# A recurrent cell scan: decayed state written by VectorE straight into the PSUM accumulator

**Profiler page.** One profiled execution on the slowest core, in us unless ns is written; L12 is line 12 of the kernel. 1 busy time (PEld: TensorE's weight loads), 2 busy tenths in 40 slices (PEclk: granted clock), 3 DMA queues, 4 the chain that ended last, 5 costly groups with the idle time before them and its releaser, 6 DMA issues. The chain is left out here.

```text
span 3268.0 us, 54826 instructions
## 1 busy us (share of the span) xinstructions
PE 2381.4 (73%) x20202; PEld 1671.8 (51%) x20202; DVE 1980.5 (61%) x4546; ACT 1063.3 (33%) x1939; POOL 998.2 (31%) x1651
## 2 busy tenths in 40 slices
PE   4599999999995869999987749960256278740454
PEld 2477666766664536666655537740144155520343
DVE  4588888888886456676634565649522266559321
ACT  3222222222222325555543326730122056620222
POOL 1344444444442121111100040000266465300465
PEclk9799999999996879999988858975565579865676
DMA  1644444444441000000000000010255100010453
GB/s 56 139 91 90 92 90 92 91 91 91 90 83 41 10 1 2 2 2 2 2 9 7 8 7 4 4 53 0 67 103 99 44 4 4 4 52 0 103 106 65
DMA packets 229199, 155.29 MB, mean 48 GB/s; under 512 B 119456, under 2 KB 219088, under 8 KB 224848
## 3 DMA queue, kind: packets, MB, share of 16 engines
q1 hardware_dynamic: 203600, 135.06, 18.5%
q0 software_dynamic: 16896, 12.60, 2.9%
q10 hardware_dynamic: 8448, 4.20, 0.4%
HBM read 127.56 MB, written 23.21 MB: 46 GB/s over the span
## 5 line engine op out<-in xcount | busy, mean ns | idle before, releaser
L2283 POOL TENSOR_TENSOR cell1s_keep<-cell1s_S,cell1s_gate 128x256 f32<-128x256 f32 x512 | 315.3, 616 | 499.2 <-DVE cell1s_decay L2308 499.2
L2354 ACT ACTIVATE cell1s_psU<-cell1s_psP 128x256 f32<-128x256 f32 x512 | 188.4, 368 | 721.1 <-PE cell1s_psP L2377 721.1
L2377 PE MATMUL cell1s_psP<-cell_dm,cell_lhs 116*128 116x128 f32 x2048 | 364.1, 300 | 10.2 <-DMA cell_dm<-cell_v 6.9
L2377 PEld LDWEIGHTS cell1s_psP<-cell_dm,cell_lhs 116*128 116x128 f32 x2048 | 267.6, 190 | 187.7 <-DVE cell_dm L2316 165.5
L2364 PE MATMUL cell1s_psR<-cell1s_S,cell1s_lhs 128*72 128x128 f32 x2056 | 317.3, 277 | 58.8 <-DVE cell1s_S L2329 39.8
L2371 PE MATMUL cell1s_psP<-cell1s_decay,ident 128*128 128x256 f32 x1024 | 308.0, 383 | 6.6 <-DVE cell1s_decay L2308 6.6
L2364 PEld LDWEIGHTS cell1s_psR<-cell1s_S,cell1s_lhs 128*72 128x72 f32 x2056 | 231.1, 143 | 100.7 <-issue 84.3
L798 DVE TENSOR_REDUCE cluster_nmax<-cluster_psQ 128x2 f32<-128x512 f32 x256 | 165.1, 687 | 160.2 <-PE cluster_psQ L989 159.3
L2308 DVE TENSOR_TENSOR cell1s_decay<-cell1s_S,cell1s_gate 128x256 f32<-128x256 f32 x512 | 217.4, 425 | 32.8 <-DMA cell1s_gate<-cell_gate 13.2
L2329 DVE TENSOR_TENSOR cell1s_S<-cell1s_wt,cell1s_keep 128x256 f32<-128x256 f32 x512 | 214.8, 420 | 9.3 <-issue 0.2
L2322 DVE TENSOR_TENSOR cell1s_wt<-cell1s_psU,cell1s_gate 128x256 f32<-128x256 f32 x512 | 212.7, 415 | 9.9 <-ACT cell1s_psU L2354 9.3
(11 more groups left out here) (469 smaller groups left out, 4995.2 us busy)
## 6 DMA issues: line engine op xcount, KB each, us to landing
cell1s_gate<-cell_gate SPq DMA_DIRECT2D x128, 544.0 KB, 8.5
moe6e_w<-in_m_w SPq DMA_DIRECT2D x48, 256.0 KB, 2.9
moe8e_w<-in_m_w SPq DMA_DIRECT2D x48, 256.0 KB, 2.8
cell_lhs<-cell_kn SPq DMA_DIRECT2D x512, 8.0 KB
cell_dm<-cell_v SPq DMA_DIRECT2D x256, 8.0 KB
moe6e_w<-in_m_w SPq DMA_DIRECT2D x48, 64.0 KB, 3.0
moe8e_w<-in_m_w SPq DMA_DIRECT2D x48, 64.0 KB, 2.9
cell_v<-cell1p_raw SPq DMA_DIRECT2D x8, 256.0 KB, 2.5
```

The source lines that it names most:

```text
L2283: g.tensor_tensor(half(keep, h).rearrange("p q (n i) -> p q n i", n=BL), half(S, h).rearrange("p q (n i) -> p q n i", n=BL), om.unsqueeze( ...
L2354: nc.scalar.activation(psU[h][:, 0:256], psP[h][:, 0:256], ACT.Tanh).then_inc(u_ready[h], 1)
L2377: last = nc.tensor.matmul(psP[h][:, x * P:(x + 1) * P], lhs2[0:DEEP, k % 2, s, h, x], dm[0:DEEP, k % 2, s, h], start=False, stop=x == 1)
```

**Starting point.**

- time, median of 3 (range): 3263.59 us (3258.41 to 3266.37)
- profiled execution: time, span: 3270.2 us, 3268.0 us
- whole span, busy: PE 73%, DVE 61%, ACT 33%, POOL 31%
- stretch 500 to 700 us, inside the scan: PE 189.77, DVE 167.42, ACT 42.69, POOL 90.36 us busy of 200 us; granted TensorE clock 1.00
- identity matmuls, whole program: 1024 of 383 ns mean, 308.0 us busy

**Reference program.**

```python
def step(S, inp):
    logits_t, k_t, v_t, beta_t, q_t = inp
    ...
    kn = k_t / (jnp.linalg.norm(k_t, axis=-1, keepdims=True) + 1e-06)
    retrieved = jnp.einsum('bnij,bnj->bni', S, kn)
    delta = v_t - retrieved
    outer = delta[..., :, None] * kn[..., None, :]
    S_upd = jnp.tanh(beta_t[..., None] * S + outer)
    w = uw[..., None, None]
    S_new = (1.0 - w) * S + w * S_upd
    Sq = jnp.einsum('bnij,bj->bni', S_new, q_t)
    ...
```

**Change tried.** VectorE multiplies the state by the decay factors straight into psP; the accumulating matmuls follow with no identity matmul, and the decay tile goes. Four matmuls ahead of the loop start each half of both banks once. GpSimd builds the operand of step t+8 after both kept states of step t, no longer between them.

```diff
-        decay = st.sb("decay", [P, 4, BL * NS])
...
+        opened = [st.sem(f"opened{h}") for h in range(2)]
...
                 for t in range(T):
                     keep_state(t, 0)
+                    keep_state(t, 1)
                     if t + CH <= T:
                         build(t + CH)
-                    keep_state(t, 1)
...
+                    if t == 0:
+                        dve.wait_ge(opened[h], 2)
                     dve.wait_ge(s_ready[h], t + 1)
-                    v.tensor_tensor(half(decay, h), half(S, h), gate[:, r, t % CH, 2 * h:2 * h + 2, 0:BL * NS],
-                                    ALU.mult).then_inc(decay_ready[h], 1)
+                    v.tensor_tensor(psP[h][:, 0:256].rearrange("p (q f) -> p q f", q=2), half(S, h),
+                                    gate[:, r, t % CH, 2 * h:2 * h + 2, 0:BL * NS], ALU.mult).then_inc(decay_ready[h], 1)
...
                     pe.wait_ge(decay_ready[h], t + 1)
-                    nc.tensor.matmul(psP[h][:, 0:256], ident[:], half(decay, h).rearrange("p q f -> p (q f)"),
-                                     start=True, stop=False)
                     if s == 0 and h == 0:
                         pe.wait_ge(rows_in[k % 2], 16 * ROW_DMAS * (k // 2 + 1))
                     pe.wait_ge(dm_ready[h], t + 1)
                     for x in range(2):
                         last = nc.tensor.matmul(psP[h][:, x * P:(x + 1) * P], lhs2[0:DEEP, k % 2, s, h, x],
-                                                dm[0:DEEP, k % 2, s, h], start=False, stop=x == 1)
+                                                dm[0:DEEP, k % 2, s, h], start=False, stop=x == 1,
+                                                skip_group_check=True)
                     last.then_inc(pre_ready[h], 1)
 
+                for h in range(2):
+                    for x in range(2):
+                        nc.tensor.matmul(psP[h][:, x * P:(x + 1) * P], ident[:], ident[:], start=x == 0, stop=x == 1)\
+                            .then_inc(opened[h], 1)
```

**Estimate beforehand.** The prediction took VectorE to set the scan's pace, at 3.42 us a step. Counting 0 to 10 us gained from the wait for the read and no difference from the PSUM target, it forecast 3258 us, between 3225 and 3290.

**Outcome.** New time over old: 1.1252, so slower.

The changed kernel takes 3670.77 us (median of 4 runs, 3669.95 to 3674.75) against 3262.22 us (median of 4, 3258.41 to 3266.37): ratio 1.1252, 95% interval 1.1237 to 1.1268. It is 408.6 us slower.

A forecast was written before the change was run, and what follows sets the result against it.

The forecast's parts named there:

- VectorE sets the pace, and TensorE's identity matmuls are off the loop: Scan: VectorE's four operations take 1.53 us per half step, about 3.07 us a step; TensorE would wait for VectorE anyway.
- The accumulating matmuls start when the masking ends, so the read's place does not move: Scan step: the read stands behind four accumulating matmuls whose start hangs on the masking, not on the identity matmuls.
- a gain of 0 to 10 us and a possible 26: Scan's wait for the read: perhaps 0.1 us a step recoverable, 26 us at most over 256 steps; 0 to 10 counted.
- A PSUM target costs what an SBUF target costs: VectorE's decay in the scan: no difference expected from writing PSUM; were it 60 ns dearer, 15 us more.
- The order of GpSimd has slack: Scan, GpSimd: the two kept states and the operand build have slack in either order; no size given.
- The clock keeps 1.00, nine to one: Scan, TensorE: a clock drop towards 1.2 GHz got one in ten, because a stretch only 53% busy had 1.00.
- The busy share itself, put at about 76%: TensorE without the identity matmuls: its busy share was to fall from 95% to about 76%.
- The price of a low clock, about 0.7 us a step and 3440 us: Rival, one in ten: towards 1.2 GHz, read and accumulation grow by half or more, some 0.7 us a step, about 3440 us.

**Why the prediction was wrong.**

The main cause: the scan, the loop of 256 time steps, starts with TensorE at a granted clock of 0.50 (1.2 GHz), and without the identity matmuls, which opened the accumulator with the decayed state, it never leaves it. The changed kernel took 3670.8 us against 3262.2; with matmuls that nobody reads in the place of the identity matmuls it took 3257.6 us, and with such matmuls in the first 8 of 256 steps alone 3275.3 us, with the clock at 1.00 all through the scan. With a pause of TensorE added before step 128 the clock fell to 0.50 and stayed there, 3483.0 us. The original kernel with the identity matmuls left out, and nothing else changed, took 3663.6 us.

Step by step:

- *VectorE sets the pace, and TensorE's identity matmuls are off the loop.* Right at the clock of before. At 1.00 without them a step took 3.49 us against 3.43 (600 us over 175 steps; the prediction had 3.42), so nothing was gained by removing them. At 0.50 it is wrong: TensorE's read and accumulation, with the masking between them, set the pace, 5.04 us a step.
- *The accumulating matmuls start when the masking ends, so the read's place does not move.* The dependency was right, the lag was not. Before, masking ended at 703.01 and the matmuls ran at 703.07, 0.06 us later; in the changed kernel with extra matmuls in its first steps alone, at 1.00, masking ended at 569.51 and they ran at 569.66, 0.15 us later, after 0.47 us of idle TensorE. The read, which stands behind them, then began 0.32 us after the new state was ready (568.27 to 568.59) instead of 0.27 (703.35 to 703.62). That 0.05 us, 256 times, is 13 us, which fits the 3275.3 us against 3260 us measured beside it. I had counted a gain of 0 to 10 us and a possible 26.
- *A PSUM target costs what an SBUF target costs.* Right to 9 ns: the decay took 452 ns in PSUM and 443 ns in SBUF under the same order of GpSimd.
- *The order of GpSimd has slack.* Right: with it alone 3262.9 us, ratio 1.0004 (0.9991 to 1.0017).
- *The clock keeps 1.00, nine to one.* This is the step that failed. The evidence for it was a stretch, 20 to 40 us, with 53% busy at 1.00, and that row cannot bear it. The clock column reads 1.00 from 0 to 20 us too, where TensorE did nothing, and inside the stretch the same pair of matmuls took 2.07 us at 29.55 us and 1.02 us at 36.63 us, so TensorE ran part of it at the low level (lines below). The stretch from 60 to 80 us, 57% busy at 0.99, would have been a sound row, but it came behind one at 1.00 that was 83% busy (16.64 us of 20). The scan enters at the low clock: the trace of before has 0.50 from 100 to 125 us, and the clock rose in a stretch in which TensorE was busy for 4.83 us of 5. The question was therefore whether the thinner scan could bring the clock up, and a stretch that enters high says only that a thin one may keep it. The two came out differently: at 70% busy the scan kept 1.00, and at 81% busy, with every matmul stretched, it did not get from 0.50 to 1.00. The expert layers of before, 13 us busy of 20 at 0.67, were a warning in the same trace. The busy share itself, put at about 76%, was 70% at the high clock.
- *The price of a low clock, about 0.7 us a step and 3440 us.* Named as the rival, with the right mechanism, and too cheap by more than half: 1.61 us a step. Half of 0.6 plus 0.7 us, counted once, is 0.65 us; but a step has two halves, with both terms on the loop in each, and they grew by more than half: the read from 0.60 to 1.06 us, the accumulation from 0.71 to 1.19. The 1.61 us are made up of the two reads, 0.46 and 0.43 us, the stretch from the accumulation's start to the next read's, 0.43 us in one half and 0.11 in the other, where the read had stood waiting for the new state before (the last two lines below, 0.88 us apart), and 0.09 us twice between masking and accumulation.

The lines of the kernel before that these two steps rest on: stretches with busy PE, PEld, DVE, ACT, POOL, granted clock, DMA share and GB/s, and matmuls with start and duration in us.

```profile
0.00:20.00 20.00, 0.00 (x0) 0.00 (x0) 5.16 (x21) 1.28 (x1) 8.87 (x8) 1.00 0.45 123
60.00:80.00 20.00, 11.41 (x32) 5.57 (x32) 10.41 (x20) 10.57 (x15) 0.00 (x0) 0.99 0.18 52
...
29.55 2.07 PE L2155 MATMUL cell1p_psA<-cell1p_hT,cell1p_win 128*128 128x512 f32 x2 [0.69 <-ACT cell1p_hT L2110]
...
36.63 1.02 PE L2155 MATMUL cell1p_psA<-cell1p_hT,cell1p_win 128*128 128x512 f32 x2
...
704.60 0.71 PE L2377 MATMUL cell1s_psP<-cell_dm,cell_lhs 116*128 116x128 f32 x4
...
705.48 0.63 PE L2364 MATMUL cell1s_psR<-cell1s_S,cell1s_lhs 128*72 128x128 f32 x4 [0.17 <-DVE cell1s_S L2329]
```

The Trainium skill, page "TensorE: Matmul & The Clock Gate", section "Part 1: The HAM clock gate (the "warmup" mystery)", says that the throttled clock is the default and that activity releases it. The trace agrees: 0.50 with TensorE almost idle from 100 to 120 us, 1.00 once the scan of before had begun, and 0.50 again after the added pause, in which TensorE was idle for 10.64 us.

Left open: how thin the first steps may be and still raise the clock. No run varied it.

**What to carry to other kernels.**

Before removing "useless" matmuls from a latency-bound loop, read the granted clock where the loop begins and not only inside it: a thinner loop that would hold the high clock may be unable to get it. Where it starts low, a short dense burst of matmuls at its head, here 16 in the first 8 steps, brought the clock up, and it held for the whole loop in all seven runs. A pause of TensorE inside the loop can lose it for good: 10.64 us did here. A second burst behind a pause was not tried. Time freed on an engine that waits anyway is worth nothing, and here, at equal clock, cost 0.4%.

**What the runs showed of the hardware that was not expected.**

- Two stable states of one instruction stream: 1.00 at 70% busy and 0.50 at 81% busy, in the same run, each held to the end of its part of the scan (over 400 us).
- The profile's clock column can read 1.00 where TensorE did not run at the full level: it does so from the span's first us, with TensorE idle, and over matmuls at 29.55 us that took twice as long as the same ones at 36.63 us (2.07 and 1.02 us). The durations of equal matmuls tell the level there.
- After an idle TensorE of 0.47 us, the accumulating matmuls started 0.14 to 0.16 us after the masking's end, in all 34 half steps from 700 to 760 us of the run with extra matmuls in the first 8 steps. In the kernel before, where TensorE had the identity matmuls until then, it was 0.05 to 0.06 us in 32 of 35 and 0.14 to 0.15 us in three. Why is not shown.
- GpSimd's operand build took 359 ns when it ran under VectorE's weighing, one of whose inputs is in PSUM, and 549 ns when moved under the state sum and the decay, which read two tensors from SBUF; the decay rose from 425 to 443 ns with it. The Trainium skill, page "SBUF — State Buffer", section "SBUF: two separate sides", says that a VectorE operation with two SBUF inputs and a GpSimd operation that reads SBUF exclude each other on a shared port pair. The longer durations of both point the same way; no run separated the port from other reasons. At the low clock, with the same order, the build took 358 ns and began under the weighing again (800.85 us, in the weighing from 800.72 to 801.14 us).
